# Transposes on TensorE by pairs of 16-bit elements, and a core's own tokens first, in an attention and gated-FFN kernel

### Which function is being tuned?

```python
xn = layernorm(x)
q, k, v = xn @ Wq.T + bq, xn @ Wk.T + bk, xn @ Wv.T + bv     # 16 heads of 128
p = softmax(causal(q @ k.T / sqrt(128)) + alibi)
s = (p @ v) @ Wo.T + bo
h = fwht(xn * SU_ug) / 64
h = silu(h @ W_gate.T * ws_gate) * (h @ W_up.T * ws_up)      # 2048 -> 8192
h = fwht(h * SU_dp) / 64
g = silu(h @ W_down.T * ws_down)                             # 8192 -> 2048
out = x + s * g
```

### What does the change do?

All transposes are done on TensorE. A chunk of exponentials and a slab of normalised x are viewed as 32-bit elements, each a pair of neighbouring 16-bit ones, and transposed with a float32 identity: two transposes for each chunk where there were four, eight for each slab where there were sixteen. ScalarE writes the exponentials and reads the transposed tiles in an order that interleaves the pairs. The results of the slots (Ob) are transposed on TensorE as well, by one 16-bit transpose each. Transposes use two PSUM banks in turn, and the results of the attention one bank (pb[5]) where they had two. LV goes from 16 to 13 and LO from 17 to 15. Loads of K, Q, V and the store of y move from ScalarE's queue to SyncE's.

The host puts a core's own tokens first, so that the first 8 slabs serve Q, the FFN and K and V: 32 slabs for 40. The keys of a chunk stand in four blocks of 128, the core's own group first. The weights' features are permuted to match the pairs (not shown).

```diff
-        return 4 * j + (r if j % 2 == 0 else 3 - r)
...
+        return 4 * j + r
+
+
+def key_order(r):
+
+    return np.array([r] + [g for g in range(4) if g != r])
...
+    Pp = [at(f"Pp{i}", [128, 256], F32, _pB + i * 1024) for i in range(NPB)]
...
+    xown = [at(f"xown{i}", [128, E], F32, A + i * E * 4) for i in range(NOWN)]
...
+    xnp = [at(f"xnp{i}", [128, E // 2], F32, D + 2 * E * 4 + i * E * 2) for i in range(2)]
...
-    LE, LT, LV, LO = 9, 11, 16, 17
+    LE, LT, LV, LO = 9, 11, 13, 15
...
-    def by_dma(k):
-        return k % 2 == 0
+
+    group_of_chunk, group_of_slot, NTG = [0] * NK, [0] * (H * NSLOT), 0
+    for i in range(NST):
+        if 0 <= i - LT < NK:
+            group_of_chunk[i - LT] = NTG
+            NTG += 1
...
-            return [8 + (m - 12) // 2] if 12 <= m < 28 and m % 2 == 0 else []
-        if m >= NU:
+        if m < NQU or m >= NU:
             return []
         kind, s, i = kv[m - NQU]
         if s < 2:
-            return [NSUB_F + 8 + i // 4] if (kind, s) == ("v", 1) and i % 4 == 2 else []
+            return [NOWN + i // 4] if (kind, s) == ("v", 1) and i % 4 == 2 else []
         i += NVS if kind == "v" else 0
-        return [NSUB_F + 4 * (s + 1) + i // 8] if 2 <= s < NSL - 1 and i % 8 == 4 else []
+        return [4 * (s + 1) + i // 8] if s < NSL - 1 and i % 8 == 4 else []
...
-        def exps_transposed(k):
-            sp.wait_ge(sem["ex"], k + 1)
-            if k >= NPT:
-                sp.wait_ge(sem["pv"], k - NPT + 1)
-            sp.dma_start_transpose(PT[k % NPT].rearrange("p (b q) -> p b q", b=4), Pb[k % NPB][:],
-                                   ).then_inc(sem["pt%d" % (k % NPT)], 16)
-
-        def result_transposed(s):
-            h, j = s // NSLOT, s % NSLOT
-            sp.wait_ge(sem["oev"], s + 1)
-            o = h * TOKF + j * 128
-            sp.dma_start_transpose(OT_sb[:, o:o + 128].rearrange("p (b q) -> p b q", b=1), Ob[s % 2][:],
-                                   ).then_inc(sem["ot%d" % (s % 2)], 16)
-
-        for i in range(NST):
-            k = i - LE - 1
-            if 0 <= k < NK and by_dma(k):
-                exps_transposed(k)
-            if 0 <= i - LO < NK and closes[i - LO]:
-                result_transposed(slot_of[i - LO])
...
-                for b in range(8):
-                    ft = half * 8 + b
-                    ins = pe.transpose(pt[half][:, b * 128:(b + 1) * 128], xn[n % 2][:, ft * 128:(ft + 1) * 128],
-                                       ident_b[:])
+                for b in range(4):
+                    o = (half * 4 + b) * 128
+                    ins = pe.transpose(pb[6 + half][:, b * 128:(b + 1) * 128], xnp[n % 2][:, o:o + 128], ident_f[:])
...
-            pe.matmul(pb[3 + i % 2][:, 0:512], qh[hp][:, j * 128:(j + 1) * 128], kh[hp][:, c * 512:(c + 1) * 512],
+            pe.matmul(pb[3 + i % 2][:, 0:512], qh[hp][:, j * 128:(j + 1) * 128],
+                      kh[hp].rearrange("p (g c t) -> p g c t", g=4, c=NSLOT)[:, :, c, :],
                       start=True, stop=True).then_inc(sem["qk"], 1)
 
+        def group_free(t):
+
+            if t >= 2:
+                pe.wait_ge(sem["pt"], t - 1)
+
         def exps_transposed(k):
-            t = k // 2
+            t = group_of_chunk[k]
             pe.wait_ge(sem["ex"], k + 1)
-            if t >= 1:
-                pe.wait_ge(sem["pt"], t)
-            for b in range(4):
-                ins = pe.transpose(pt[1][:, b * 128:(b + 1) * 128], Pb[k % NPB][:, b * 128:(b + 1) * 128],
-                                   ident_b[:])
+            group_free(t)
+            for b in range(2):
+                ins = pe.transpose(pb[6 + t % 2][:, b * 128:(b + 1) * 128], Pp[k % NPB][:, b * 128:(b + 1) * 128],
+                                   ident_f[:])
             ins.then_inc(sem["tp"], 1)
+
+        def result_transposed(s):
+            t = group_of_slot[s]
+            pe.wait_ge(sem["oev"], s + 1)
+            group_free(t)
+            pe.transpose(pt[t % 2][:, 0:128], Ob[s % 2][:], ident_b[:]).then_inc(sem["tp"], 1)
 
         def times_v(k):
             h, j, c = chunks[k]
             hp = h % 2
-            if by_dma(k):
-                pe.wait_ge(sem["pt%d" % (k % NPT)], 16 * (k // NPT + 1))
-            else:
-                pe.wait_ge(sem["pt"], k // 2 + 1)
+            pe.wait_ge(sem["pt"], group_of_chunk[k] + 1)
             if j == 0:
                 pe.wait_ge(sem["vh%d" % hp], 16 * (h // 2 + 1))
-            s = slot_of[k]
-            if c == 0 and s >= 2:
-                pe.wait_ge(sem["oev"], s - 1)
+            if c == 0 and slot_of[k] >= 1:
+                pe.wait_ge(sem["oev"], slot_of[k])
             for b in range(4):
-                n = 4 * c + b
-                ins = pe.matmul(pb[5 + s % 2][:, 0:129], PT[k % NPT][:, b * 128:(b + 1) * 128],
-                                vh[hp][:, n * 130:n * 130 + 129], start=(n == 0), stop=(n == 4 * j + 3))
+                n = NSLOT * b + c
+                ins = pe.matmul(pb[5][:, 0:129], PT[k % NPT][:, b * 128:(b + 1) * 128],
+                                vh[hp][:, n * 130:n * 130 + 129], start=(c == 0 and b == 0), stop=(c == j and b == 3))
             ins.then_inc(sem["pv"], 1)
 
         def step(i):
             if i < NK:
                 scores(i)
-            if 0 <= i - LT < NK and not by_dma(i - LT):
+            if 0 <= i - LT < NK:
                 exps_transposed(i - LT)
+            if 0 <= i - LO < NK and closes[i - LO]:
+                result_transposed(slot_of[i - LO])
...
-                dv.wait_ge(sem["ot%d" % (s % 2)], 16 * (s // 2))
-            own.after(dv.reciprocal(rinv[:, s % 2:s % 2 + 1], pb[5 + s % 2][:, 128:129]))
-            dv.tensor_scalar(Ob[s % 2][:], pb[5 + s % 2][:, 0:128], rinv[:, s % 2:s % 2 + 1], None,
+                dv.wait_ge(sem["tp"], group_of_slot[s - 2] + 1)
+            own.after(dv.reciprocal(rinv[:, s % 2:s % 2 + 1], pb[5][:, 128:129]))
+            dv.tensor_scalar(Ob[s % 2][:], pb[5][:, 0:128], rinv[:, s % 2:s % 2 + 1], None,
                              ALU.mult).then_inc(sem["oev"], 1)
 
         def step(i):
             if i < NK:
                 distances(i)
+            if 0 <= i - LV < NK and closes[i - LV]:
+                result_scaled(i - LV)
             if 0 <= i - 1 < NK:
                 maximum(i - 1)
-            if 0 <= i - LV < NK and closes[i - LV]:
-                result_scaled(i - LV)
...
+                dst = xnT[s % 2].rearrange("p (b e t) -> p b e t", b=8, e=2)[:, half * 4:half * 4 + 4, :, r * 128:(r + 1) * 128]
+                ac.activation(dst, pt[half].rearrange("p (b t e) -> p b e t", b=4, e=2), AF.Copy).then_inc(sem["tev"], 1)
...
-                if by_dma(k):
-                    ac.wait_ge(sem["pt%d" % ((k - NPB) % NPT)], 16 * ((k - NPB) // NPT + 1))
-                else:
-                    ac.wait_ge(sem["tp"], (k - NPB) // 2 + 1)
-            ac.activation(Pb[k % NPB][:], row[k % NR][:], AF.Exp, bias=mn[:, s % 6:s % 6 + 1],
+                ac.wait_ge(sem["tp"], group_of_chunk[k - NPB] + 1)
+            ac.activation(Pb[k % NPB].rearrange("p (b q t) -> p b t q", b=2, t=2),
+                          row[k % NR].rearrange("p (b t q) -> p b t q", b=2, t=2), AF.Exp, bias=mn[:, s % 6:s % 6 + 1],
                           scale=-1.0).then_inc(sem["ex"], 1)
 
         def exps_out(k):
-            ac.wait_ge(sem["tp"], k // 2 + 1)
+            t = group_of_chunk[k]
+            ac.wait_ge(sem["tp"], t + 1)
             if k >= NPT:
                 ac.wait_ge(sem["pv"], k - NPT + 1)
-            ac.activation(PT[k % NPT][:], pt[1][:, 0:512], AF.Copy).then_inc(sem["pt"], 1)
+            ac.activation(PT[k % NPT].rearrange("p (b t q) -> p b t q", b=2, t=2),
+                          pt[t % 2][:, 0:512].rearrange("p (b q t) -> p b t q", b=2, t=2),
+                          AF.Copy).then_inc(sem["pt"], 1)
+
+        def result_out(s):
+            t, o = group_of_slot[s], s // NSLOT * TOKF + s % NSLOT * 128
+            ac.wait_ge(sem["tp"], t + 1)
+            ac.activation(OT_sb[:, o:o + 128], pt[t % 2][:, 0:128], AF.Copy).then_inc(sem["pt"], 1)
 
         def step(i):
             if 0 <= i - LE < NK:
                 exps(i - LE)
-            if 0 <= i - LT < NK and not by_dma(i - LT):
+            if 0 <= i - LT < NK:
                 exps_out(i - LT)
+            if 0 <= i - LO < NK and closes[i - LO]:
+                result_out(slot_of[i - LO])
...
```

More of the change, by code:

```diff
@@ L39, in grp, with chunk_place, build_tails, build_ramp @@
     def grp(self, j, r):
-        return 4 * j + (r if j % 2 == 0 else 3 - r)
[L43 to L57, removed]
+        return 4 * j + r
+def key_order(r):
+    return np.array([r] + [g for g in range(4) if g != r])
+def chunk_place(r):
+    return (key_order(r)[:, None] * 128 + np.arange(128)[None, :]).reshape(-1)
+def build_tails(r):
+    x, p = chunk_place(r)[None, :], np.arange(128)[:, None]
```

(181 more changed lines are left out.)

1 line of the change is left out of this document (removed), and 6 rows, old and new, of the table S_NAMES.

### What does the profiler show before the change?

One profiled execution on the slowest core, in us unless ns is written; L12 is line 12 of the kernel. 1 busy time (PEld: TensorE's weight loads), 2 busy tenths in 40 slices (PEclk: granted clock), 3 DMA queues, 4 the chain that ended last, 5 costly groups with the idle time before them and its releaser, 6 DMA issues.

```text
span 2942.4 us, 49123 instructions; the slowest of 8 cores (2923.7 to 2942.4 us)
## 1 busy us (share of the span) xinstructions
PE 2875.5 (98%) x16256; PEld 1428.4 (49%) x16256; DVE 1336.4 (45%) x2382; ACT 977.2 (33%) x1563; POOL 140.2 (5%) x271
## 2 busy tenths in 40 slices
PE   5999999999999999999999999999999999999999
PEld 3444444444444445455555555555555544444444
DVE  5421232132131117788788888878878402411011
ACT  3311011211212124555555555555555423300000
POOL 1000000000000000000000000000000000000000
PEclk9999999999999999999999999999999999999999
DMA  9877331231231247977777877877776577766663
GB/s 234 199 150 147 87 110 53 79 96 51 81 87 58 62 128 141 121 139 134 138 133 133 141 134 132 144 133 134 135 117 118 100 171 191 186 130 122 123 128 84
DMA packets 327682, 366.71 MB, mean 125 GB/s; under 512 B 190736, under 2 KB 256400, under 8 KB 318224
## 3 DMA queue, kind: packets, MB, share of 16 engines
q0 software_dynamic: 37872, 136.33, 30.2%
q1 hardware_dynamic: 237296, 139.30, 22.0%
q10 hardware_dynamic: 52272, 87.95, 9.4%
HBM read 385.75 MB, written 71.57 MB: 155 GB/s over the span
## 4 chain that ended last, share of the span: by engine, by line
PE 93%; DMA 5%; DVE 1%; issue 1%; ACT 0%; SPq 0%; ACTq 0%; DVEq 0%
PE pb L676 29%; PE pb L588 15%; PE pb L729 15%; PE pb L580 14%; PE pb L639 4%; PE pb L612 4%; PE pb L695 4%; PE pb L567 3%; PE pb L621 2%; DMA PT<-P 1%; DMA q_scr<-kst 1%; DMA xh_scr<-vst 1%; PE pb L527 1%; PE pb L719 1%; PE pb L655 1%; DMA xc<-xf 1%
## 5 line engine op out<-in xcount | busy, mean ns | idle before, releaser
L676 PE MATMUL pb<-xh,wring 128*128 128x512 bf16 x4096 | 991.1, 379 | 1.8 <-ACT xh L953 1.8
L676 PEld LDWEIGHTS pb<-xh,wring 128*128 128x128 bf16 x4096 | 379.6, 98 | 360.3 <-issue 5.8
L729 PE MATMUL pb<-z,wdring 128*128 128x512 bf16 x2048 | 452.0, 379 | 0.0
L580 PE MATMUL pb<-xnT,wk_b 128*128 128x512 bf16 x2048 | 449.1, 380 | 0.0
L588 PE MATMUL pb<-wv_b,xnT 128*128 128x512 bf16 x2048 | 446.6, 379 | 0.0
L964 ACT ACTIVATE P<-row,mn 128x512 bf16<-128x512 f32 x576 | 389.9, 715 | 60.1 <-ACT yr L983 29.0
L836 DVE TENSOR_REDUCE mnc<-row 128x1 f32<-128x512 f32 x576 | 390.4, 678 | 0.0
L826 DVE SCALAR_TENSOR_TENSOR row<-ramp,pb 128x512 f32<-128x512 f16 x448 | 306.1, 683 | 112.7 <-PE pb L612 92.1
L812 DVE TENSOR_TENSOR vst<-pb,bvB 128x512 bf16<-128x512 f32 x128 | 88.4, 691 | 509.2 <-PE pb L588 500.2
L729 PEld LDWEIGHTS pb<-z,wdring 128*128 128x128 bf16 x2048 | 200.4, 98 | 241.7 <-issue 0.2
L580 PEld LDWEIGHTS pb<-xnT,wk_b 128*128 128x128 bf16 x2048 | 200.2, 98 | 240.1 <-issue 2.2
(11 more groups left out here) (71 smaller groups left out, 1627.1 us busy)
## 6 DMA issues: line engine op xcount, KB each, us to landing
xin<-x SPq DMA_DIRECT2D x32, 1024.0 KB, 6.5
wring<-wg POOLq DMA_DIRECT2D x64, 512.0 KB, 6.6
wring<-wup POOLq DMA_DIRECT2D x64, 512.0 KB, 6.7
wdring<-wd POOLq DMA_DIRECT2D x64, 512.0 KB, 7.0
v_scr<-vst SPq DMA_DIRECT2D x64, 260.0 KB, 3.3
k_scr<-kst ACTq DMA_DIRECT2D x128, 128.0 KB, 1.9
y_scr<-yr ACTq DMA_DIRECT2D x64, 256.0 KB, 6.4
yin<-y_scr SPq DMA_DIRECT2D x16, 1024.0 KB, 9.0
```

What stands on the lines that cost most here:

```text
L580: ins = pe.matmul(bank[:, 0:512], wk_b[:, i * E + ft * 128:i * E + ft * 128 + 128], xs[:, ft * 512:ft * 512 + 512], start=(ft == 0), stop= ...
L676: ins = pe.matmul(pb[bank][:, 0:UCH], wring[n % 3][:, ft * 128:ft * 128 + 128], xh[:, ft * TOKF + u * UCH:ft * TOKF + u * UCH + UCH], star ...
L729: ins = pe.matmul(pb[bank + u][:, 0:UCH], w, zap(c, u), start=(c == 0), stop=(c == NCH - 1))
```

### What were the times without the change?

| | before |
|---|---|
| time, median of 3 runs (lowest, highest) | 2953.82 us (2937.49, 3101.13) |
| the profiled execution: time, span of its slowest core | 2943.93 us, 2942.4 us |
| TensorE (PE) busy | 2875.5 us, 98% |
| VectorE (DVE) busy | 1336.4 us, 45% |
| ScalarE (ACT) busy | 977.2 us, 33% |
| DMA moved | 366.71 MB in 327682 packets |

### What was predicted before the run?

The prediction took TensorE, busy for 98% of the span, as the bound. Chunks +29, slabs -8, -7, results +7 and waits -9 made 12 us more on about 2945 us; with waits allowed it said 2955 us, between 2912 and 3020.

### Did it help?

Slower: a run takes 1.3% more time than it did.

The kernel became slower by about 1.3%: 2983.61 us median (2982.43 to 2985.07, 4 runs), and the ratio to the time before is 1.0129 with a 95% interval of 1.0080 to 1.0178. In some executions of the kernel before and of the experiments one die ran at a lower clock; ratios, and times quoted of the experiments, leave those out.

A forecast was written before the change was run, and what follows sets the result against it.

The forecast's parts named there:

- the eight slabs: Slabs no longer transposed on TensorE, since 32 remain of 40: 8 x 0.90 = 7 us less.
- the results: 128 slot results in the attention, transposed on TensorE instead of by DMA: 128 x 0.055 = 7 us more.
- the waits for transposes by DMA: TensorE's waits for transposes by DMA were to be removed: 9 us less.
- the doubled copies: ScalarE takes out twice as many attention chunks, 288 x 0.596 = 172 us more, yet stays under TensorE's pace.
- the prediction's own sum: Chunks +29, slabs -8, -7, results +7, waits -9: in sum 12 us more, at about 0.08 us a 32-bit transpose.
- The chunks' term: Attention chunks, all transposed on TensorE by two 32-bit transposes each, at about 0.08 us: 29 us more.
- the gain of the slabs by pairs: 32 slabs with eight 32-bit transposes each for sixteen of 16 bits, at about 0.08 us: 8 us less.
- the few us allowed for waits: Attention waits from the single result bank and chunks wanted two steps later instead of five: a few us more.
- these waits ahead of the first slabs: The 33.6 us before the first slabs, set by VectorE, were to stay.
- the 0.11 us price: Upper price of a 32-bit transpose: chunks rise by 64 us, slabs stay, 55 us more in sum.

### Why was the prediction partly right?

**The main cause, outright.** The change is slower because the attention's TensorE, which had no idle time to give, now transposes all 576 chunks instead of 288, at 0.22 us each: +62 us, and 128 results at 0.056 us: +7 us. Viewing two 16-bit elements as one of 32 bits saves nothing, because two 32-bit transposes of 128 columns take 0.2196 us and four 16-bit ones 0.2236 us. With one of the two 32-bit transposes left out, and everything else kept, the kernel took 2929.19 us for 2983.61, and the attention of a core 1244.5 us for 1299.6 (half of each transposed chunk is old data there).

**What was right.** That TensorE sets the pace, and that the time moves by its own work: attention 1235.4 to 1299.6 us on core 3, of which its added work explains 64.0 us. That some seven microseconds go with the eight slabs (8 x 0.90 us), seven come with the results, and that the waits for transposes by DMA vanish. That ScalarE can take the doubled copies: with its exponential put back from 868 to 720 ns by 16-bit transposes the kernel was no faster, 2989.93 and 2992.13 us. That the time stays within 2%: it rose by 1.3% (0.8 to 1.8%), but that was partly luck. With the true price of a 32-bit transpose the prediction's own sum gives 55 us more, 1.9%; terms that it missed took 17 of them back.

**The step that failed is the size of one term.** The trace before showed no 32-bit transpose, and its time was put at "about 0.08 us", a middle between 0.055, the price of a 16-bit one, and 0.11, twice that. It measured 0.110 us (half of 0.2196), the upper end. The chunks' term was then +62 us instead of +29, and the gain of the slabs by pairs 1 us (0.87 for 0.90, 32 times) instead of 8. The sum came to 12 us more, which on the base of 2945 us is 2957 us, before the few us allowed for waits; the forecast said 2955 us. Measured are 2983.61 us, 39 us above that base.

**Terms that were missed, smaller.**

- The start of the attention came 14.2 us earlier on core 3 (1101.0 to 1086.8), not 7: with half the slabs of the Q stage gone, TensorE's waits for VectorE's normalised slabs fell from 33.9 to 27.2 us as well. The prediction had put all of these waits ahead of the first slabs and said that they stay. Those ahead of the first four do (27.9 and 27.2 us); three later ones, 6.0 us between 119 and 148 us, went with the slabs for K and V that had been transposed there.
- The multiplications with V pace at 0.227 us for 0.236, 5 us in sum. They do so too (0.226 us) with the chunks' transposes put back as before, so it is not the transposes that bring it; what does is not shown.
- The attention of the slowest core before had lost 14 us against a core with hardly any waits on DMA (1249.7 us for 1235.4), where 9 had been counted.

From the slowest core before to the slowest after, the start comes 15.5 us earlier (1102.3 to 1086.8), the attention takes 49.9 us more (1249.7 to 1299.6) and what follows it 3.7 us more, of which 2.5 us are waits of the output projection for ScalarE: in sum 38.1 us (2942.4 to 2980.5), and not the 55 us that the 0.11 us price had given.

**The single result bank and the shorter lead cost next to nothing.** The prediction allowed a few us for them: one PSUM bank for the results where there had been two, and a transposed chunk wanted two steps later instead of five. After the change the steps that begin a slot, where the first multiplication with V needs the result bank free, were late by 0.4 us in sum between 1200 and 2300 us. With one of the two transposes of a chunk left out they were late by 6.2 us: the bank begins to count only when the steps get shorter.

**The two halves of the change.** With the attention put back as before and the new slabs kept, the kernel took 2925.47 and 2932.64 us, where before took 2944.52 to 2954.99 on the same chip. By these times own tokens first, with the new slabs and the order of the keys, is worth 12 to 30 us; the start of the attention on core 3 came 13.6 us earlier (1101.0 to 1087.4). The other half, the transposes moved from DMA to TensorE, costs 51 to 58 us of the kernel's time, 65 us of attention on core 3, which hardly waits on DMA (1235.0 to 1299.6 us), and some 14 us less on the core that had been held up before (1249.7 us).

What stays open is why a 32-bit transpose takes twice as long. Its load takes 141 ns, that of a 16-bit one 98 ns. The Trainium skill, "TensorE: Matmul & The Clock Gate", section "Weight-path perf modes — Fast Weight Load (FWL) and DoubleRow", says that the fast weight load isn't used for FP32; these load times agree with it. But a lone 32-bit transpose, whose load (0.14 us) had run beneath the 0.216 us score matmul ahead of it, still took 0.1095 us to the next start (mean of the steps in which a result's transpose follows), which speaks for the streaming. Transposing 64 queries for 128 was to tell the two apart, but it took 3057.27 us: the load of 64 rows no longer ran beneath the matmul ahead, a cost of its own.

### What carries over to other kernels?

Packing 16-bit data in pairs halves the number of TensorE transposes, but here not their time; where the bound is TensorE's time, not its instructions, nothing is gained. A transpose taken from DMA to a TensorE that is saturated costs its whole pace, so weigh it against the few waits on DMA that it removes (here 65 us of attention against some 14). When a price is not in the trace, work out the sum at both bounds and ask what the hardware must do for each, rather than take the middle.

### What did the runs show of the hardware?

- A 128x128 transpose of 32-bit elements on TensorE paces at 0.110 us, one of 16 bits at 0.056 us: the same bytes in the same time.
- ScalarE's exponential that writes 16-bit results with every second element skipped takes 868 ns for 512 elements instead of 715, while its copy from PSUM that reads them so stays at 596.
- VectorE's emptying of a single result bank shows in TensorE's list of waits as 1.1 us, but the starts of the matmuls that need the bank were late by 6.2 us in sum: most of such short stalls show only in the distances between starts.
- A weight load of 64 rows began 0.31 us in the mean after the start of the 128-row score matmul ahead of it, whose pace is 0.22 us; a load of 128 rows began with that matmul. A step with a pair of such transposes took 0.14 us longer, although they streamed half the columns.
